# Keeping 34 of 49 chunks of x in SBUF, folding the means into the subtractions, and regrouping the gathers in a two-layer graph kernel

## What was changed

In stage two, x of the last 34 chunks goes to a tile in SBUF instead of `x_mid`, and stage three reads it there; `x_mid` carries the first 15 chunks, the first four of which are read back before the wait for the last adds of layer 1. Each mean (a sum times -1/48, in an instruction of its own) is folded into the subtraction that uses it, which becomes a scalar_tensor_tensor on the sums; the two steps that scaled a variance by EPS are folded into later instructions. All blocks of stage one use one group of four adds, and two gathers follow each block's adds, where before pairs of adds and pairs of gathers took turns in the first 18 blocks. The ring of gathered nodes grows from 24 to 34 blocks, and 32 blocks instead of 31 are gathered ahead of the first add. Tiles that only stage one uses are freed after it, and the ring lies among them.

```diff
-AHEAD = 24
+AHEAD = 34
 ARRIVE = 8
 LAG = 18
 LAG1 = 4
 AHEAD1 = 6
-FIRST = 3
+FIRST = 4
+BEHIND = 2
...
+RES = 34
+POOL_SET = 15
...
-def window0(b):
-    return 2 if b < NBLOCK - PRERUN else TILES
-
-
-def window1(b):
-    return TILES
-
-
-def place(t, w):
-    return sum(P * (u % w + 1) for u in range(t))
-
-
-WIN = max(place(TILES, 2), place(TILES, TILES))
+def place(t):
+    return sum(P * (u + 1) for u in range(t))
...
+        x_res = sb("x_res", [P, RES * NR + TILES, H])
+
+        def x_rows(b):
+            if b < NBLOCK - RES:
+                return x2[b % 2][:, :, :]
+            at = (NBLOCK - 1 - b) * NR
+            return x_res[:, at:at + G, :]
...
-                sp.dma_start(x_mid[b], x2[b % 2][:, TILES:G, :].rearrange("p r w -> p (r w)")).then_inc(x_stored[b % 2], 16)
+                if b < NBLOCK - RES:
+                    sp.dma_start(x_mid[b], x2[b % 2][:, TILES:G, :].rearrange("p r w -> p (r w)")).then_inc(x_stored[b % 2], 16)
                 if b + T2S < NBLOCK:
                     load_chunk(b + T2S)
-            sp.wait_ge(x_stored[0], 16 * uses(NBLOCK - 1, 2))
-            sp.wait_ge(x_stored[1], 16 * uses(NBLOCK - 2, 2))
+            for p in range(2):
+                sp.wait_ge(x_stored[p], 16 * ((NBLOCK - RES - 1 - p) // 2 + 1))
+
+            def load_mid(b):
+                if b < NBLOCK - RES:
+                    sp.dma_start(x_last[b % SLOTS][:, :], x_mid[b]).then_inc(last_in[b % SLOTS], 16)
+
+            for b in range(SLOTS):
+                load_mid(b)
             sp.wait_ge(S["added1"], 16 * COLS)
             for b in range(NBLOCK):
                 s = b % SLOTS
                 need(sp, S["out_done"], b - SLOTS + 1)
                 sp.dma_start(agg_last[s][:, :], agg1_chunks[b]).then_inc(last_in[s], 16)
-                sp.dma_start(x_last[s][:, :], x_mid[b]).then_inc(last_in[s], 16)
+                if b >= SLOTS:
+                    load_mid(b)
...
-                if t % window0(b) == 0:
+                if t == 0:
                     need(pool, S["added0"], 16 * c)
                 pool.indirect_dma_start(agg0, bass.IndirectOffsetOnAxis(ap=once[b % LAG][:, t:t + 1], axis=0),
                                         sums[b % LAG][:, t, :], None, compute_op=ALU.add).then_inc(S["added0"], 16)
@@ -465,19 +475,13 @@
             for b in range(NBLOCK):
                 pool.wait_ge(S["once_done"], b + 1)
                 pool.wait_ge(S["sums_copied"], b + 1)
-                more = b + PRERUN
-                add0(b, 0)
-                add0(b, 1)
-                if more < NBLOCK:
-                    need(pool, S["hdst_done"], more - AHEAD + 1)
-                    need(pool, S["weight_done"], more - AHEAD + 1)
-                    gather_tile(more, 0)
-                    gather_tile(more, 1)
-                add0(b, 2)
-                add0(b, 3)
-                if more < NBLOCK:
-                    gather_tile(more, 2)
-                    gather_tile(more, 3)
+                for t in range(TILES):
+                    add0(b, t)
+                for c in range(PRERUN * TILES + BEHIND * b, PRERUN * TILES + BEHIND * (b + 1)):
+                    if c < COLS:
+                        if c % TILES == 0:
+                            room(c // TILES)
+                        gather_tile(c // TILES, c % TILES)
...
-            def dense_mean(c):
+            def dense_centre(c):
                 dve.wait_ge(S["dsum_done"], c + 1)
-                V.tensor_scalar(dmean[:, :], dsum[:, :], -1.0 / H, None, ALU.mult).then_inc(S["dmean_done"], 1)
-
-            def dense_centre(c):
-                dve.wait_ge(S["dmean_done"], c + 1)
                 need(dve, S["rl_done"], c)
                 need(dve, S["sqd_done"], c)
-                V.tensor_tensor(dc[:, :, :], xn[c % 2][:, :].rearrange("p (r f) -> p r f", f=H), cols(dmean[:, :], H),
-                                ALU.add).then_inc(S["dc_done"], 1)
+                V.scalar_tensor_tensor(out=dc[:, :, :], in0=cols(dsum[:, :], H), scalar=-1.0 / H,
+                                       in1=xn[c % 2][:, :].rearrange("p (r f) -> p r f", f=H), op0=ALU.mult, op1=ALU.add).then_inc(S["dc_done"], 1)
...
-                same_up_to(b, window0(b), src_all, ahead, 0, 2)
+                same_up_to(b, src_all, ahead, 0, 2)
+                same_up_to(b, src_all, ahead, 2, 3)
                 dve.wait_ge(S["xsum_done"], b + 1)
-                V.tensor_scalar(xmean[:, :], xsum[:, :], -1.0 / H, None, ALU.mult).then_inc(S["xmean_done"], 1)
-                same_up_to(b, window0(b), src_all, ahead, 2, 3)
-                dve.wait_ge(S["xmean_done"], b + 1)
                 need(dve, S["ecsq_done"], b)
-                V.tensor_tensor(ec[:, :, :], node[:, :, 0:H], cols(xmean[:, :], H), ALU.add).then_inc(S["ec_done"], 1)
-                same_up_to(b, window0(b), src_all, ahead, 3, 4).then_inc(S["same_done"], 1)
+                V.scalar_tensor_tensor(out=ec[:, :, :], in0=cols(xsum[:, :], H), scalar=-1.0 / H, in1=node[:, :, 0:H], op0=ALU.mult,
+                                       op1=ALU.add).then_inc(S["ec_done"], 1)
+                same_up_to(b, src_all, ahead, 3, 4).then_inc(S["same_done"], 1)
                 if b + 1 < NBLOCK:
                     dense_sum(b + 1)
                 dve.wait_ge(S["sqd_done"], b + 1)
-                need(dve, S["std_done"], b)
-                V.tensor_reduce(var[:, TILES:G], sqd[s][:, :, :], AX_X, ALU.add).then_inc(S["var_d_done"], 1)
+                need(dve, kept_stored[s], 16 * (b // 2))
+                V.tensor_reduce(kept_out[s][:, PC + G + TILES:KEPT], sqd[s][:, :, :], AX_X, ALU.add).then_inc(S["var_d_done"], 1)
                 dve.wait_ge(S["ecsq_done"], b + 1)
-                V.tensor_reduce(var[:, 0:TILES], ecsq[:, :, :], AX_X, ALU.add).then_inc(S["var_e_done"], 1)
+                V.tensor_reduce(kept_out[s][:, PC + G:PC + G + TILES], ecsq[:, :, :], AX_X, ALU.add).then_inc(S["var_e_done"], 1)
...
-                V.tensor_scalar(kept_out[s][:, PC + G:KEPT], var[:, :], EPS / H, EPS * EPS, ALU.mult, ALU.add).then_inc(S["es_done"], 1)
...
-                V.tensor_scalar(rmean[:, :], rsum[:, :], -1.0 / H, None, ALU.mult).then_inc(S["rmean_done"], 1)
...
-                V.tensor_tensor(kept_out[s][:, 0:PC].rearrange("p (r f) -> p r f", r=NR), rl[s][:, :, :], cols(rmean[:, :], H),
-                                ALU.add).then_inc(S["pc_done"], 1)
+                dve.wait_ge(S["rsum_done"], b + 1)
+                V.scalar_tensor_tensor(out=kept_out[s][:, 0:PC].rearrange("p (r f) -> p r f", r=NR), in0=cols(rsum[:, :], H),
+                                       scalar=-1.0 / H, in1=rl[s][:, :, :], op0=ALU.mult, op1=ALU.add).then_inc(S["pc_done"], 1)
...
-                V.tensor_scalar(mmean[:, :], msum[:, :], -1.0 / H, None, ALU.mult).then_inc(S["mmean_done"], 1)
-                dve.wait_ge(S["mmean_done"], b + 1)
                 need(dve, S["sums_done"], b - 1)
-                V.tensor_tensor(msg[s][:, :, 0:H], raw[:, :, :], cols(mmean[:, :], H), ALU.add).then_inc(S["msg_done"], 1)
+                V.scalar_tensor_tensor(out=msg[s][:, :, 0:H], in0=cols(msum[:, :], H), scalar=-1.0 / H, in1=raw[:, :, :], op0=ALU.mult,
+                                       op1=ALU.add).then_inc(S["msg_done"], 1)
...
-                    V.tensor_scalar(amean[:, :], asum[:, :], -1.0 / H, None, ALU.mult).then_inc(S["amean_done"], 1)
...
-                    V.tensor_scalar(nmean[:, :], stat[:, :], -1.0 / H, None, ALU.mult).then_inc(S["nmean_done"], 1)
...
-                    V.tensor_tensor(ac[:, :, :], on_a[:, 0:TILES, 0:H], cols(amean[:, :], H), ALU.add).then_inc(S["ac_done"], 1)
+                    V.scalar_tensor_tensor(out=ac[:, :, :], in0=cols(asum[:, :], H), scalar=-1.0 / H, in1=on_a[:, 0:TILES, 0:H],
+                                           op0=ALU.mult, op1=ALU.add).then_inc(S["ac_done"], 1)
...
-                    V.tensor_tensor(cen[:, :, :], x2b[:, :, :], cols(nmean[:, :], H), ALU.add).then_inc(S["cen_done"], 1)
+                    dve.wait_ge(S["stat_done"], e + 1)
+                    V.scalar_tensor_tensor(out=cen[:, :, :], in0=cols(stat[:, :], H), scalar=-1.0 / H, in1=x2b[:, :, :], op0=ALU.mult,
...
-                    V.tensor_scalar(armean[:, :], arsum[:, :], -1.0 / H, None, ALU.mult).then_inc(S["armean_done"], 1)
...
-                    V.tensor_scalar(kin_a[:, ES:ES + TILES], avar[:, :], EPS / H, EPS * EPS, ALU.mult, ALU.add).then_inc(S["aes_done"], 1)
...
-                    need(dve, x_stored[b % 2], 16 * (b // 2))
-                    V.tensor_tensor(x2[b % 2][:, :, :], ygam[:, :, :], on[:, :, 0:H], ALU.add).then_inc(S["x2_done"], 1)
+                    if b < NBLOCK - RES:
+                        need(dve, x_stored[b % 2], 16 * (b // 2))
+                    V.tensor_tensor(x_rows(b), ygam[:, :, :], on[:, :, 0:H], ALU.add).then_inc(S["x2_done"], 1)
...
-                dve.wait_ge(last_in[s], 32 * uses(b, SLOTS))
```

(120 more changed lines are left out.)

97 lines of the change are left out of this document (16 added, 81 removed).

## The computation

```python
# layer 0
h = jnp.maximum(_layernorm(x, axis=-1), 0.0)
gate = jax.nn.silu(edge_attr @ W1.T + b1) @ W2.T + b2
ei = emb[atom_z[src]]
ej = emb[atom_z[dst]]
gate = gate + jnp.sum(ei * (ej @ adaptW.T), axis=-1, keepdims=True)
cw = jnp.where(distances < CUTOFF, 0.5 * (jnp.cos(jnp.pi * distances / CUTOFF) + 1.0), 0.0)
mj = node_mult[dst]
msg = gate * h[dst] * (cw * mj)[:, None]
agg = jax.ops.segment_sum(msg, src, num_segments=N)
tot = jax.ops.segment_sum(mj, src, num_segments=N)
agg = agg / jnp.clip(tot, 1e-08, None)[:, None]
x = x + (_layernorm(h + agg) * gamma + beta)
...
# layer 1
h = jnp.maximum(_layernorm(x, axis=-1), 0.0)
h1 = jax.nn.relu(jnp.einsum('ni,rij->nrj', h, weight1) + bias1)
h2 = jnp.einsum('nrj,rjo->nro', h1, weight2)
msg = h2[src, rel_type] * norm
agg = jax.ops.segment_sum(msg, dst, num_segments=N)
x = x + jax.nn.relu(agg + bias2)
```

## The kernel as it stood

| what | value |
|---|---|
| time, median of 3 | 1632.94 us (1632.65 to 1640.82) |
| profiled execution, its own time | 1638.52 us |
| span of its trace | 1636.4 us |
| VectorE (DVE) busy | 1357.8 us, 83% |
| TensorE (PE) matmuls busy | 1094.1 us, 67% |
| GpSimd (POOL) busy | 1066.2 us, 65% |
| ScalarE (ACT) busy | 608.8 us, 37% |
| DMA traffic | 298.63 MB, 182 GB/s in the mean |
| mean granted TensorE clock | 0.614 of full speed |

### Its profile

How to read it: one execution, slowest core, us unless ns; L and a number is a source line. 1 busy time by engine, 2 the same in 40 slices (tenths; PEclk the granted TensorE clock), 3 DMA queues, 4 the chain that set the end, 5 groups by cost and what they waited for, 6 DMA issues and landing times.

```text
span 1636.4 us, 20388 instructions
## 1 busy us (share of the span) xinstructions
PE 1094.1 (67%) x5054; PEld 796.5 (49%) x5054; DVE 1357.8 (83%) x4378; ACT 608.8 (37%) x1423; POOL 1066.2 (65%) x808
## 2 busy tenths in 40 slices
PE   4888888898898898700067777777777777780000
PEld 2666666666676667500045555555555555550000
DVE  6989999999999999600599999999999999973666
ACT  2545455444444444300144444444444444440000
POOL 6656578787766555666458888888888888862000
PEclk8656666666666666555566666666666666675555
DMA  7999976666666666322556666666666666636999
GB/s 237 318 313 315 320 200 156 149 149 148 158 140 147 142 142 152 61 10 10 165 162 160 156 159 161 156 161 164 155 164 159 160 162 157 159 52 212 414 414 378
DMA packets 165337, 298.63 MB, mean 182 GB/s; under 512 B 75034, under 2 KB 91627, under 8 KB 164324
## 3 DMA queue, kind: packets, MB, share of 16 engines
q1 hardware_dynamic: 89172, 253.42, 45.8%
q0 software_dynamic: 68992, 24.64, 17.5%
q10 hardware_dynamic: 7056, 19.27, 2.9%
HBM read 209.28 MB, written 127.50 MB: 206 GB/s over the span
## 4 chain that ended last, share of the span: by engine, by line
POOL 22%; DVE 20%; DMA 18%; issue 15%; PE 9%; ACT 1%; SPq 0%; POOLq 0%; ACTq 0%; DVEq 0%
POOL agg L454 14%; DMA kept_out<-x_mid 7%; PE ps_s L549 4%; POOL agg L497 3%; POOL nodes L413 3%; DVE same L824 3%; DMA agg<-y,once 2%; DMA agg<-ysq,once 2%; DVE ynrm L1037 2%; DVE x L1042 2%; PE ps_k L623 2%; POOL t L487 2%; DMA agg<-u,once 2%; DMA agg<-ynrm,once 2%; DVE ygam L1039 2%
## 5 line engine op out<-in xcount | busy, mean ns | idle before, releaser
L497 POOL DMA_INDIRECT agg<-sums,once x196 | 336.4, 1716 | 76.9 <-issue 57.7
L549 PEld LDWEIGHTS ps_s<-msg,same 128*128 128x128 f32 x1816 | 357.1, 302 | 33.5 <-issue 31.2
L549 PE MATMUL ps_s<-msg,same 128*128 128x48 f32 (+1 forms) x1816 | 361.9, 381 | 3.2 <-DVE msg L932 2.2
L413 POOL DMA_INDIRECT nodes<-in_table,dst_all x196 | 200.3, 1022 | 105.4 <-issue 52.5
L487 POOL DMA_INDIRECT t<-agg,src_all x196 | 211.1, 1077 | 84.3 <-issue 55.8
L623 PE MATMUL ps_k<-h_t,rw_sb 56*128 56x256 f32 x588 | 116.2, 508 | 152.9 <-issue 93.6
L623 PEld LDWEIGHTS ps_k<-h_t,rw_sb 56*128 56x128 f32 x588 | 59.1, 229 | 187.1 <-issue 108.2
L535 PE MATMUL ps_k<-types_lo,low_hot 128*128 128x392 bf16 x196 | 94.9, 484 | 66.6 <-DVE low_hot L798 46.3
L636 PE MATMUL ps_m<-hid,rw_sb 128*64 128x256 f32 x588 | 135.3, 630 | 0.0
L804 DVE SCALAR_TENSOR_TENSOR t<-iota_hi,hi_all,ps_k 128x392 f32<-128x392 f32 x196 | 113.8, 617 | 1.9 <-PE ps_k L536 1.5
L604 PE MATMUL ps_t<-ident,h 128*128 128x128 f32 x98 | 26.3, 359 | 129.7 <-DVE h L1031 124.3
(11 more groups left out here) (155 smaller groups left out, 2684.7 us busy)
## 6 DMA issues: line engine op xcount, KB each, us to landing
agg<-in_both SPq DMA_DIRECT2D x14, 2758.0 KB
t<-agg SPq DMA_DIRECT2D x49, 784.0 KB
kept<-kept_out SPq DMA_DIRECT2D x49, 404.0 KB
kept_in<-kept SPq DMA_DIRECT2D x49, 404.0 KB
agg<-bias_rows SPq DMA_DIRECT2D x49, 384.0 KB
x_mid<-x SPq DMA_DIRECT2D x49, 384.0 KB
rows<-in_src_rows SPq DMA_DIRECT2D x49, 256.0 KB
rows<-in_dst_rows SPq DMA_DIRECT2D x49, 256.0 KB
```

What stands on the lines that cost most here:

```text
L413: pool.indirect_dma_start(nodes[s][:, t, :], None, table, bass.IndirectOffsetOnAxis(ap=dst_all[:, c:c + 1], axis=0)).then_inc(nodes_in[b % ...
L497: pool.indirect_dma_start(agg1, bass.IndirectOffsetOnAxis(ap=once1[b % LAG1][:, t:t + 1], axis=0), sums1[b % LAG1][:, t, :], None, compute ...
L549: last = mm(ps_s[:, t * width:(t + 1) * width], kept_same[:, at:at + P], m[:, v, :], start=(v == t), stop=(v == a + w - 1))
```

## A guess before measuring

Bounds: GpSimd's chain of adds in stage one, a ring through ac in stage two, DMA in stage three. Savings of 40, 8 and 32 us sum to 80; allowing for contention, 1556 us was predicted, range 1533 to 1584.

## On the chip

Run time went down by 4.7%.

| | before | after |
|---|---|---|
| time, median | 1633.03 us (1632.65 to 1640.82) | 1555.18 us (1552.19 to 1560.75) |
| span of the trace | 1636.4 us | 1551.4 us |
| VectorE busy | 1357.8 us | 1328.8 us, 86% |
| TensorE matmuls busy | 1094.1 us | 1134.8 us, 73% |
| GpSimd busy | 1066.2 us | 1060.9 us, 68% |

The ratio is 0.9533, with a 95% interval of 0.9512 to 0.9555: 78 us less in the medians. The two spans, of one profiled execution each, lie 85 us apart, and a split by stage shows where. The cuts are the starts of the last add of layer 0 and of the last add of layer 1.

The account below looks back on a forecast made before the run.

Parts of the forecast that it names:

- Stage one, predicted 40 us less: Stage one, bound by GpSimd's chain of adds: the new order of adds and gathers saves 40 us.
- The price of 10.5 us: Stage one: a block of the new order takes about 10.5 us while the engines compute, against 13.3 us in pairs.
- the 50 of the sum: First 18 blocks of stage one: 2.8 us less each, 50 us in all.
- The charge of 8 us: Stage one: gathers now last until block 34, charged with 0.5 us for each of 16 blocks.
- The step that failed: First 18 blocks of stage one: larger 0/1 matrices cost VectorE and TensorE less than removed small instructions free; no size given.
- Stage two, predicted 8 us less: Stage two: two removed means ahead of ac overlap their neighbours, saving 0.15 us a block, 8 us in all.
- a ring: Stage two's bound: h2, VectorE's wide steps, ac, ScalarE's squares and relu, TensorE's products and sums, estd.
- Stage three, predicted 32 us less: Stage three, bound by DMA: without the read of x a chunk takes 1.96 us, not 2.9; 32 us with early loads.
- The saving of 0.87 us a chunk: Stage three: each of 34 chunks saves 0.87 us, with the early loads 32 us.
- The way in which it could have ended slower: Large subtractions double if scalar_tensor_tensor with a broadcast sum runs at half rate; VectorE bounds stage one, near 1640 us; slower 0.02.
- 3 were taken off for contention: Stage one: contention of gathers with adds can eat part of the 40 us, so 1556 us was forecast.

## Afterwards

### Why the prediction was right

The change took 78 us off 1633 us, as 1555.18 against the predicted 1556. The main cause is the order in which GpSimd adds and gathers in stage one, above all that half of the gathers moved from the first 18 blocks, where GpSimd was issuing nearly all the time, to later ones, where it waited for landings. The order of pairs put back, with its smaller 0/1 matrices, costs 33 us, x in SBUF taken back is a close second with 31 us, and the folded means taken back cost 4 us, which is within the noise.

**Stage one, predicted 40 us less, measured 44.** The step was that adds in pairs with gathers between cost 13.3 us a block, and four adds with two gathers behind them 10.5 us. The kernel before started the adds of its first 16 blocks from 213.0 to 430.1 us, 13.6 us each; the changed kernel from 214.1 to 391.8 us, 11.1 us each. That is 39 of the 44 us. The price of 10.5 us was too low by 0.6, as landings during compute are longer than in the drain: in stage one the next group started 5.3 us after the fourth add at 330.66 us had started, where in the drain an add lands 3.0 us after its start. So the first 18 blocks gave 45 us (199.6 after 244.9 us), not the 50 of the sum. The charge of 8 us for gathers that now reach further into the stage was too high: from block 18 to the last add the two kernels took 320.6 and 320.8 us. The two errors nearly cancel (the sum's 42 us, taken as 40, against 44), and in part that is luck.

Where the time went is read from the rows of GpSimd in the first 18 blocks. In the kernel before, the adds' rows take 120 us, the 72 gathers' rows 78 us, the waits for landings 9 us, and nearly all the rest is the usual 0.30 us before each instruction. One of its blocks, with no wait in it:

```profile
274.47 1.61 POOL L454 DMA_INDIRECT agg<-y,once  x1 [0.30 <-issue]
276.38 1.58 POOL L454 DMA_INDIRECT agg<-y,once  x1 [0.30 <-issue]
278.27 1.02 POOL L413 DMA_INDIRECT nodes<-in_table,dst_all  x1 [0.30 <-issue]
279.60 1.18 POOL L413 DMA_INDIRECT nodes<-in_table,dst_all  x1 [0.30 <-issue]
281.08 1.61 POOL L454 DMA_INDIRECT agg<-y,once  x1 [0.30 <-issue]
282.99 1.58 POOL L454 DMA_INDIRECT agg<-y,once  x1 [0.30 <-issue]
284.88 1.32 POOL L413 DMA_INDIRECT nodes<-in_table,dst_all  x1 [0.30 <-issue]
286.51 0.97 POOL L413 DMA_INDIRECT nodes<-in_table,dst_all  x1 [0.30 <-issue]
```

In the changed kernel the adds' rows take 119 us, the 36 gathers' rows 38 us and the waits 14 us. The other gathers, 32 of them, stand in blocks 18 to 33, where the waits for landings fall from 56 to 10 us and the blocks together take 175 us, after 176.

The mechanism is shown by two kernels that took it back. With adds in pairs again, and all else as changed, the kernel took 1598.2 us, 0.974 of before. With four adds in a group but four gathers behind them, it took 1586.5 us, 0.968; its first 16 blocks took 13.2 us each, where the kernel before took 13.6. So the group of four is not enough: in the block read, four adds and four gathers keep GpSimd issuing for 12.7 us, longer than the landing that they hide. Two gathers, 2.6 us of issue, fit into the landing, and the other gathers move into the landings of later blocks, which had been empty. This rests on an add's row ending well before the add has landed: the fourth add at 330.66 us has a row of 1.59 us, and the next group, whose own gap would be 0.30 us, still waited until 335.99 us. The Trainium skill, Perfetto Trace Analysis, "DMA Instruction — SWDGE (GPSIMD)", says that the profiled end of such an instruction is when its descriptors are written, not when the data has moved. The trace agrees with that.

Most of the gain is thus the spreading of the gathers: with four gathers behind each group the kernel is 24 us slower than the changed one by the ratios. The larger group gives some 10 us between the kernels with pairs and with four gathers, whose intervals overlap. Pairs of adds with one gather behind each, which would spread the gathers without the larger group, were not tried.

**The step that failed** was the one on compute in stage one: that the larger 0/1 matrices of the first 18 blocks cost VectorE and TensorE less than the removed small instructions free. It did not become faster: the last block's keys were written at 681.1 us, after 678.1 before. VectorE was relieved, though by less than the rows of the removed instructions add up to: in the whole kernel 441 instructions with 92 us of rows are gone, and VectorE is busy 29 us less. Their rows overlap those of their neighbours, and the larger matrices cost it 11.5 us: with the pairs of adds and the small matrices put back it was busy for 1317.3 us instead of 1328.8. TensorE was not relieved at all: from 30 to 680 us its matmuls were busy 604.6 us after 577.5, and its products with the 0/1 matrices alone 173.1 us after 143.9 (152.1 with the small matrices put back). One kernel each tells the terms apart by the last keys: with folded means and small matrices they were written at 673.2 us, with folded means and large matrices at 681.1, with separate means and small matrices (the kernel before) at 678.1. So the larger matrices cost more than the removed instructions freed, some 8 us against 5 by these traces; a third kernel with the stage-one compute of the changed one had 684.7 us, so the sizes are rough. The windows over the last 210 us of that compute, before and then after (busy us of PE, PEld, DVE, ACT and POOL, granted clock, DMA share, GB/s):

```profile
470.00:680.00 210.00, 190.24 (x897) 147.75 (x897) 200.88 (x765) 99.38 (x184) 125.26 (x79) 0.63 0.60 136
```
```profile
470.00:680.00 210.00, 195.12 (x896) 152.76 (x896) 195.99 (x693) 100.86 (x188) 149.19 (x101) 0.61 0.61 141
```

VectorE's 4.9 us less of work turned into waits. From 30 to 681 us it waited for these (us in total, times, longest), before and then after:

```profile
DVE glog L919 <- PE ps_s L587: 8.0, 11, 0.7
DVE rstd L902 <- ACT kept_out L686: 5.5, 14, 1.7
DVE rstd L902 <- issue: 5.0, 7, 1.3
DVE glog L919 <- issue: 3.4, 4, 1.0
```
```profile
DVE rstd L890 <- ACT kept_out L688: 20.3, 31, 1.6
DVE glog L907 <- PE ps_s L589: 18.5, 26, 0.7
```

Together 22 us became 39 us. It did no harm to the sum, because in both kernels the last add starts 53 us or more after the last keys are written. With the means as instructions of their own again, and all else as changed, the last keys were written at 682.4 us and the last add of layer 0 started at 741.4; a kernel on the same chip with the means folded and the same stage one had 680.7 and 741.1 us. Relief of VectorE gave stage one nothing that these traces can show.

**Stage two, predicted 8 us less, measured 6.6.** The step was that the stage runs in a ring through `ac`, where the two removed means overlap their neighbours and save about 0.15 us a block. With the means apart again stage two took 709.7 us, where the two kernels that changed only stage one's order took 701.0 and 701.3 us: 8.4 us or a little more, 0.17 us a block. The rows of the three means take 0.162, 0.366 and 0.160 us a block in the kernel before, four times as much, but they overlap their neighbours: VectorE was busy for 622.0 us of stage two with the means apart and for 610.6 and 610.2 us without them. These are single traces; the kernel's time rose by 4 us, within the noise.

**Stage three, predicted 32 us less, measured 34.4.** The step was three transfers of 0.393 MB a chunk at the full DMA rate becoming two, 2.9 us becoming 1.96; the trace has 1.95 us for resident chunks. The saving of 0.87 us a chunk that was counted does not follow from these two figures, which give 0.94, 32 us for 34 chunks. With all x stored and read again, and all else as changed, stage three took 146.3 us instead of 114 and the kernel 1590.2 us. The stage now stands at two bounds: the DMA share is 0.99, and VectorE's two instructions of 0.96 us follow each other almost without a gap (1.2 us of waiting before the additions to x of all 34 resident chunks).

**The way in which it could have ended slower** was a scalar_tensor_tensor with a broadcast sum at half the rate. It did not occur: the subtraction over 768 elements took 949 ns after 952 before, the one over 384 took 553 ns in both. The Trainium skill, VectorE: DVE Perf Modes, "The TRN2 errata — SBUF-src ops pay a fixed extra latency per instruction", gives (N + 151) / 0.96 ns for an fp32 tensor_tensor; that is 957 ns for 768 elements, an estimate from that page, and the trace agrees within 1% for both instructions.

**The total** came within 1 us of the forecast, closer than its parts. The stages of the two traces add up to 85 us less and the medians to 78; the three sums were 80 us, of which 3 were taken off for contention that no run was made to measure.

### What to carry to other kernels

Where a chain of dependent indirect DMAs sets the time, price a link as issue of the group plus its landing, and give the issuing engine as much other work behind each group as fits into the landing, and no more: two gathers (2.6 us) fitted, four did not. Look first at where that engine waits and where it issues without a pause: here the work was moved from the second kind of stretch to the first. Less work on an engine that is 96% busy brought nothing here, where a chain of adds ends the stage later; ask for each stage which wait ends last. An intermediate tensor that stays in SBUF saves its bytes at the full DMA rate, but look how near the next engine is to full: here 34 resident chunks took VectorE's share of stage three from 66% to 87%.

### What the runs showed of the hardware

TensorE's granted clock was lower in the traces of the kernels with folded means. From 210 to 470 us of stage one it was 0.64 with the means as instructions of their own and 0.61 with them folded, means over the two levels of 1.2 and 2.4 GHz; TensorE's busy time rose from 233.49 to 240.51 us for nearly the same matmuls (1111 and 1102). The kernel before, with separate means, also had 0.64; two further kernels with folded means and the same matrices had 0.61, and one with folded means and small matrices 0.62. Before that stretch, from 30 to 210 us, there is no such order: 0.60 and 0.65 with separate means, 0.60 to 0.69 with folded ones. These are single traces, and over whole executions the changed kernel alone ranges from 0.609 to 0.619, so the cause isn't shown; which activity decides on the level was not tried. First the row with the means apart, then that of the changed kernel:

```profile
210.00:470.00 260.00, 233.49 (x1111) 181.25 (x1110) 248.98 (x940) 124.10 (x229) 204.69 (x144) 0.64 0.67 154
```
```profile
210.00:470.00 260.00, 240.51 (x1102) 189.10 (x1102) 242.05 (x859) 123.55 (x228) 204.32 (x143) 0.61 0.66 153
```
